# The exponentials of two batches' expert gates formed on GpSimd as powers of e

**Profiler page.** How to read it: one execution, slowest core, us unless ns; L and a number is a source line. 1 busy time by engine, 2 the same in 40 slices (tenths; PEclk the granted TensorE clock), 3 DMA queues, 4 the chain that set the end, 5 groups by cost and what they waited for, 6 DMA issues and landing times.

```text
span 493.3 us, 10171 instructions
## 1 busy us (share of the span) xinstructions
PE 443.2 (90%) x3586; PEld 374.2 (76%) x3586; DVE 367.2 (74%) x816; ACT 326.2 (66%) x523; POOL 181.1 (37%) x221
## 2 busy tenths in 40 slices
PE   5797989999998986897989799999999999999992
PEld 3364666777865654486979699999899897998972
DVE  4456777887777965556889998888778879787971
ACT  2133677676556535759679578888777969768860
POOL 5144340463428437021544334423221223223423
PEclk9799999999899988987999999999999999999997
DMA  7676535445233114681558678777787797978822
GB/s 238 188 212 189 193 120 175 163 143 162 88 125 141 48 56 147 199 326 24 207 165 238 214 222 259 232 249 232 234 284 221 221 313 209 302 235 263 254 31 35
DMA packets 44623, 93.18 MB, mean 189 GB/s; under 512 B 6990, under 2 KB 30350, under 8 KB 38684
## 3 DMA queue, kind: packets, MB, share of 16 engines
q1 hardware_dynamic: 35340, 81.56, 49.4%
q0 software_dynamic: 7152, 9.46, 9.5%
q10 hardware_dynamic: 2080, 1.49, 1.0%
HBM read 63.10 MB, written 14.32 MB: 157 GB/s over the span
## 4 chain that ended last, share of the span: by engine, by line
PE 64%; DVE 16%; ACT 6%; issue 6%; DMA 6%; SPq 1%; POOL 1%; ACTq 1%; DVEq 0%; POOLq 0%
PE bank L1420 17%; PE S L1384 13%; PE bank L1487 6%; DVE nmax L976 5%; PE S L1519 5%; DMA w_in<-in_W 3%; PE bank L1479 3%; PE S L1397 3%; PE bank L1470 3%; PE bank L1462 2%; PE bank L1554 2%; PE S L1542 2%; PE bank L1562 2%; ACT prob L1290 1%; ACT hf L1194 1%
## 5 line engine op out<-in xcount | busy, mean ns | idle before, releaser
L581 POOL DMA_INDIRECT out<-y,slot x39 | 75.1, 1926 | 161.7 <-DVE y L884 101.1
L976 DVE TENSOR_REDUCE nmax<-S 128x4 f32<-128x1024 f32 x64 | 78.4, 1224 | 43.1 <-PE S L1519 42.8
L1384 PE MATMUL S<-xgT,Q 128*128 128x256 f32 x512 | 98.1, 291 | 5.3 <-DVE xgT L850 5.3
L1290 ACT ACTIVATE prob<-S 128x1024 f32<-128x1024 f32 x64 | 65.8, 1027 | 36.7 <-PE S L1542 35.1
L1384 PEld LDWEIGHTS S<-xgT,Q 128*128 128x128 f32 x512 | 80.5, 193 | 6.6 <-issue 6.5
L1194 ACT ACTIVATE hf<-S,b1c 128x256 f32<-128x256 f32 x128 | 53.3, 468 | 33.2 <-PE S L1384 25.0
L1420 PE MATMUL bank<-W2p,hp 128*128 128x256 f32 x528 | 69.5, 289 | 5.7 <-DVE y L880 5.6
L1384 PE MATMUL S<-xgT,K 128*128 128x256 f32 x256 | 73.3, 286 | 0.0
L1420 PEld LDWEIGHTS bank<-W2p,hp 128*128 128x128 f32 x528 | 66.1, 195 | 6.3 <-issue 6.3
L823 DVE TENSOR_TENSOR K<-w_in,Q 128x1024 fp32r<-128x1024 f32 x46 | 56.1, 1223 | 17.7 <-ACT Q L1154 17.6
L866 DVE TENSOR_TENSOR hp<-hf,hp 128x512 fp32r<-128x512 f32 x64 | 44.0, 687 | 14.2 <-ACT hp L1214 14.2
(11 more groups left out here) (222 smaller groups left out, 823.3 us busy)
## 6 DMA issues: line engine op xcount, KB each, us to landing
w_in<-in_W SPq DMA_DIRECT2D x46, 1024.0 KB
K<-flat_k SPq DMA_DIRECT2D x24, 256.0 KB, 2.4
Q<-flat_q SPq DMA_DIRECT2D x24, 256.0 KB
xg<-lists SPq DMA_DIRECT2D x16, 265.0 KB
b_in<-in_b SPq DMA_DIRECT2D x23, 128.0 KB
lists<-zero SPq DMA_DIRECT2D x9, 265.0 KB, 3.2
cin<-in_ctxT SPq DMA_DIRECT2D x8, 256.0 KB, 4.1
xin<-in_x SPq DMA_DIRECT2D x8, 256.0 KB, 4.3
```

What stands on the lines that cost most here:

```text
L581: st_y[i % 4].after(pool.indirect_dma_start(out=out, out_offset=bass.IndirectOffsetOnAxis(ap=slot[i % 4][:, t:t + 1], axis=0), in_=y[i % 2 ...
L976: max_done.after(dve.tensor_reduce(nmax[n % 4][:, :, :, m].rearrange("p t r -> p r t"), S1[:].rearrange("p r (t k) -> p r t k", t=TT), AX. ...
L1290: exp_done.after(act.activation(prob[s % 4][:].rearrange("p r t l -> p (r t l)"), S2[:].rearrange("p r l -> p (r l)"), ACT.Exp, scale=SCALE))
L1384: ins = pe.matmul(h_bank[pair][:, u, 0:n], W1p[k][a][:, kc, m * P:(m + 1) * P], xgT[k][c][:, kc, 0:n], start=(j == 0), stop=(j == len(term ...
```

**Starting point.**

- median of 3 runs: 496.18 us (495.3 to 497.86)
- the profiled execution: 494.83 us, span 493.3 us
- TensorE busy: 443.2 us, 90% of the span
- VectorE busy: 367.2 us, 74%
- ScalarE busy: 326.2 us, 66%
- GpSimd busy: 181.1 us, 37%
- chain that ended last: PE 64%, DVE 16%, ACT 6%, issue 6%, DMA 6%
- mean granted clock of TensorE: 0.958

**Task.**

```python
# x, ctx: (8, 256, 256); 16 heads of 16; 8 experts, hidden 1024
x = x + xattn(layernorm(x), ctx, ctx)
h = layernorm(x).reshape(-1, 256)
gate = softmax(h @ w_gate.T, axis=-1)
topk_scores, topk_idx = top_k(gate, 2)
cw = (one_hot(topk_idx, 8) * topk_scores[..., None]).sum(axis=1)
a = gelu(einsum('td,edh->teh', h, W1) + b1)
y = einsum('teh,ehd->ted', a, W2) + b2
x = x + einsum('ted,te->td', y, cw)
```

**Modification.** The exponentials of groups 4 and 5 (`gate_exp` of 4 and up: batches 6 and 7) leave ScalarE. GpSimd raises a constant tile, filled with e, to the power of the logits, in the same steps, behind the scatters of the step. The constant has 2 x 8 elements in each partition, as the logits of one batch have.

```diff
+        euler = sb(top, "euler", [P, TT, NE])
...
             pool_const.after(pool.memset(half[:], -0.5))
+            pool_const.after(pool.memset(euler[:], float(np.e)))
...
+            def gate_power(i):
+                pool.wait_ge(*emptied_at("logits", i))
+                lg_exp.after(pool.tensor_tensor(lg[:, 0:TT], euler[:], lg[:, 0:TT], ALU.pow))
...
                 for step, i, j in SCATTERS:
                     if step == s:
                         scatter(s, i, j)
+                if "gate_exp" in now and now["gate_exp"] >= 4:
+                    gate_power(now["gate_exp"])
                 if s in POOL_TILES:
                     add_to_output(POOL_TILES[s])
...
-                if "gate_exp" in now:
+                if "gate_exp" in now and now["gate_exp"] < 4:
                     gate_exp(now["gate_exp"])
```

**Forecast.** The prediction took VectorE's wait for batch 7's late power on GpSimd, with TensorE needing its results at once, as the bound: 2.1 us less 0.2 us gained is 1.9 us on 496.2, about 498.0 us, within 495.4 to 500.0.

**After the run.** Run time went up by 0.67%.

| | before | after |
|---|---|---|
| median | 493.75 us (19 runs) | 497.65 us (19 runs) |
| range | 490.6 to 497.86 us | 493.84 to 503.5 us |
| ratio, 95% interval | | 1.0067 (1.0039 to 1.0096) |
| profiled execution | 494.83 us, span 493.3 us | 498.36 us, span 496.7 us |
| ScalarE busy | 326.2 us | 320.8 us |

The change makes the kernel 0.67% slower, 3.3 us of 493.75. The first three runs before the change had a median of 496.18 us; with 16 more it fell to 493.75 us. Every ratio in this document compares fast runs only, without those over 1.5% above the fastest run of the same kernel, so it can differ from the quotient of the medians. Each trace is one execution.

The account below looks back on a forecast made before the run.

Parts of the forecast that it names:

- Four table loads and two exponentials: On ScalarE, where attention ends and expert tiles begin: 7.7 us freed, 0.2 us gained at batch 7, nothing at batch 6.
- Batch 6's power has time: On GpSimd: batch 6's power can start at 230 and is wanted at 238.7, so nothing waits.
- The power of 16 elements takes 3.5 us: On GpSimd: up to 0.28 us an element gives at most 4.6 us; less with a fixed start, taken as 3.5 us.
- It starts near 259.9 us behind the scatters: Batch 7's power on GpSimd ends near 263.4; VectorE wants it at 261.26 and stands still 2.1 us.
- The sum: Whole kernel: VectorE's 2.1 us wait, passed on to TensorE, less 0.2 us gained, makes 1.9 us slower.
- 498.0 us: Whole kernel's forecast time; chances: faster by over 0.5% 0.08, within 0.5% 0.53, slower by over 0.5% 0.39.
- The way to the other side: Power under 1.3 us, VectorE never waits, hand-over's second half closes up about 1.5 us: 494.7 us; no separate chance given.

**Why the prediction was right, and what it left out.**

The main cause: batch 7's power on GpSimd takes 3.18 us and starts only behind four indirect transfers at 260.04 us, so VectorE waits 1.67 us for the gates, and TensorE 1.46 us behind it. In the traces this delay cost 1.57 us. A further 1.27 us were lost some 20 us later, because the delay moved a stop of 3.17 us in TensorE's work and the engine then worked 6.2 us in place of 3.4 us at 1.2 GHz. That the power's late end causes both is shown by what removes both: with batch 7's exponential back on ScalarE, and batch 6's alone on GpSimd, the kernel took 1.0009 (0.9971 to 1.0047) of the time before; with a product of 0.46 us in the power's place 0.9971 (0.9926 to 1.0017); with batch 7's power alone on GpSimd 1.0070 (1.0037 to 1.0102), as much as the whole change, 1.0067 (1.0039 to 1.0096).

Point by point:

- **Four table loads and two exponentials, 7.7 us, leave ScalarE and bring 0.2 us.** Right, though 2.17 of the 7.7 us were a wait: ScalarE's busy time fell by 5.4 us. The kernel with a product in the power's place shows the gain alone: 0.1 us over the 38 us of the trace in which the change acts. In the changed kernel ScalarE started its next Gelus 4.6 us sooner, but the ones behind them waited 2.44 us for VectorE. The Trainium skill, page "ScalarE: Activation LUTs", section "What ACT_TABLE_LOAD costs", gives about 1,283 ns for a load and about 1,380 ns more of drain for every switch of tables. The loads agree, 1.28 us each in the kernel before; the drain is not in its trace, where batch 6's exponential began at 230.45 us behind a load that ended at 230.44 and the next Gelu followed the load back in the same way, so a switch cost 1.3 us here.
- **Batch 6's power has time.** Right: it ran from 230.3 to 233.3 us and was read at 239.15 us. With batch 6's power alone on GpSimd the kernel took 1.0009 (0.9971 to 1.0047) of the time before.
- **The power of 16 elements takes 3.5 us, with an upper bound of 4.6 us worked out from the power of 2 elements and a cast.** Near: 3.18 us at batch 7 and 2.95 us at batch 6. The bound, which put 0.28 us on each element, held and was far off; 2, 12 and 16 elements took 0.74, 2.54 and 3.07 us, some 0.17 to 0.18 us for each more than 2. The Trainium skill, page "GPSIMD Engine Reference", section "3.1 Elementwise — side-by-side cycle accounting", gives about 2.6 cycles an element for a plain addition of two tensors. For 16 elements that is about 42 cycles, or 35 ns at the 1.2 GHz at which the page counts, an estimate. The product of 16 elements took 0.24 and 0.46 us here; no run varied its size, so its share by element is not shown. The power of 16 elements took 7 to 13 times as long as the product.
- **It starts near 259.9 us behind the scatters, and VectorE stands still for 2.1 us.** Right: it started at 260.04, VectorE waited 1.67 us, and TensorE 1.46 us behind it. Set ahead of the two scatters the power ended 0.8 us before the gates were read, and the wait was gone.
- **The sum, 1.9 us slower.** This is the term that was mis-sized: the change costs 3.3 us in the runs. The wait, less 0.1 us, gives 1.57 us. The rest was missing from the sum: around a later stop of 3.17 us, which was there before, the clock was at 1.2 GHz for 6.8 us in place of 3.4 us, and the 24 matmuls behind the stop took 5.46 in place of 4.60 us. That cost another 1.27 us. The prediction carried the delay through this stop as a plain shift and did not ask what the clock would do around it. The two make 2.83 us; the remaining 0.5 us to the 3.3 us of the runs is within their interval.
- **498.0 us, most likely within 0.5%.** The time was 497.65 us, but the kernel before was 493.75 us with more runs, not 496.18 us, so it is in part luck that the time came out this near: the start was 2.4 us too high and the loss 1.4 us too small, and the two errors partly cancel. Of the chances the likeliest, within 0.5%, missed by a little: 0.67%, with an interval from 0.39 to 0.96%.
- **The way to the other side, 1.5 us faster by ScalarE's freed time.** It did not happen even where a product of 0.46 us stood in the power's place: 0.9971 (0.9926 to 1.0017) in the runs, 0.1 us in the trace.

What stays open: why the low clock lasted longer. A kernel whose power took 12 elements stopped TensorE 0.84 us at the same place as the changed one, and one with the power twice 4.35 us, and both had the short stretch, 3.4 us, at the 3.2 us stop. So an earlier stop alone does not do it. In seven of the eight kernels the clock fell at the same place to 0.3 us, though the 3.2 us stop moved by up to 1.7 us; only in the two where the stop went on for 0.6 to 0.7 us after the fall did the clock stay low for 6.8 us. That fits a matter of where the stop lies, but the reason is not shown. The kernel with 12 elements was also slower in its runs (1.0063, 3 us) than the 0.84 us that its trace shows, and that is unexplained.

**What to carry to other kernels.**

Before moving a small operation to a less busy engine, look at when that engine's queue lets it start and who reads it, not at its share of busy time: GpSimd was busy 37% of the span, and yet the power started 3.6 us after its input was there. Time freed on an engine that then waits for another is worth next to nothing; 7.7 us off ScalarE brought 0.1 us. And where TensorE stops for some microseconds further on, a shift ahead of that stop may not stay a plain shift: here 1.57 us became 2.83 us.

**What the runs showed of the hardware that was not expected.**

- With the same stop of 3.17 to 3.19 us in TensorE's work the clock was at 1.2 GHz for 3.4 us in six traces, the one before among them, and for 6.8 us in two, at 1.27 us of loss. The two losses were alike to 0.02 us although their traces were 0.8 us apart.
- The clock did not fall where the stop ended: it fell 0.8 to 1.0 us after TensorE had resumed in five traces, and 0.3 to 0.7 us before it resumed in three.
- A stop of 4.35 us brought 6.8 us at 1.2 GHz, one of 1.46 us at the same place none.
- The same power of 16 elements took 2.95 us on GpSimd where the engine had been idle, 3.18 us behind an indirect transfer and 2.89 us right behind another power; the same product took 0.24 us idle and 0.46 us behind a transfer.
